# A pre-activation convolution on eight cores: the second image in three strips of 64 rows, with row differences nested twice

## Chip, cores and metric

The kernel runs on all 8 cores of one Trainium2 chip. Each core takes two of the 16 images and works alone; no core waits for another. The time is the device time of the slowest core, in microseconds.

## What is computed

```python
def _gn(v, G=32, eps=1e-5): ...            # group norm, two channels in a group
def _forward(x, w1, b1, w2, b2, lk_filter, fusion_w, fusion_b):
    F_att, F_idt = x[:, :16], x[:, 16:]
    pooled = F_att.mean(axis=(2, 3))
    h1 = gelu(pooled @ w1.T + b1)
    k = (h1 @ w2.T + b2).reshape(B, 16, 3, 3)      # a 3x3 filter for each image and channel
    out_dk = sum(xp[:, :, i:i + H, j:j + W] * k[:, :, i, j] ...)
    out_lk = conv(F_att, lk_filter, 13x13, padding 6)
    out = concatenate([out_lk + out_dk, F_idt])
    return einsum('bchw,oc->bohw', out, fusion_w) + fusion_b
x = x + _forward(_gn(x), ...)              # x is 16 x 64 x 192 x 192, float32
```

## The kernel before

**Convolution.** The 13 by 13 filter and the 3 by 3 filter of the image are one filter on the first 16 channels. The rows of an image lie in blocks of `PH = 4`, and 128 partitions hold 2 columns by 4 rows by 16 channels. An output block row needs four input block rows, each with four column shifts `m`. Both sides are split in a high and a low fp16 half, so one block of weights is three matmuls: high by high, low by high, high by low. Two tricks of differences save products: even and odd columns are formed from three (`XE`, `XS`, `XO`), and even and odd block rows from three (`JA`, `JB`, `JAB`). Together these are 9 products per strip, each of 8 blocks (7 in the three `XO` products, where two half-filled blocks are packed in one, `pair_rows`, `wq`), 207 matmuls of 192 columns. A strip is 32 rows, an image has T = 6 strips and the core S = 12. Strips 0 and 1 are computed directly, without differences, in 288 matmuls of 384 columns, while the weights of the rest are made.

**Supply of a strip.** SyncE (its queue is SP) loads the raw rows (`load_raw`). ScalarE normalises them (`normalise`, L640) and takes the odd columns (`odd_columns`, L663); GpSimd subtracts columns and rows (`differences`, L527 to L532); ScalarE rounds to the high half (`split_high`, L690 and L691), GpSimd forms the low half (`split_low`, L566). TensorE waits for it at the strip's start (`z_ready`).

**Joining.** ScalarE scales product 0 (`share`, L700). VectorE adds the others to it in order (`add_product`, L993); it can't start on a strip before `share`. ScalarE copies the sums of a strip into the tiles of x (`place`, L709), four copies for each of two halves.

**Fusion.** Each tile of 16 rows of x sits in one of `R = 10` slots. A unit is 4 rows of x in two halves, 384 columns: TensorE multiplies it with the 1x1 filter (`fuse`, L1304, fp32, two passes) and VectorE writes it back with bias and residual (`evacuate`, L1015). There are 96 units. TensorE has two banks for them, so unit g waits for the evacuation of unit g - 2. `FUSE_STEP` says how many units stand in a strip, and `fusions` spreads them between its products. After a tile's last unit SP loads the next residual (`rest`), stores the tile and refills a slot.

**Statistics.** Group norm needs sums over a whole image before its first use: VectorE reads six chunks of the 16 channels (`chunk_statistics`, L844) and 12 tiles of the others (`tile_statistics`, L851, three instructions a tile). Three small matmuls on TensorE (`x_group_of`, `x_all_of`, `x_bias_of`; for the 16 channels `att_group_of`, `att_all_of`, `hidden_of`) stand between the products, and each waits for VectorE.

All engines run an order that is written out in the code: each instruction waits where it stands, and what is behind it on its engine waits too.

Of the kernel before, what the change touches and what calls it, by code (L numbers as in the profile page):

```python
# [32 lines left out]
ATT = 16  # L33
# [11 lines left out]
NR = 4  # L45
NQ = 2 * NR
ROWS = NQ * PH
T = H // ROWS
S = B * T
NP = NR * NW  # L50
ZR = NR + 1
ZI = 2 * ZR + 1
ZC = 4 * MW

# [24 lines left out]
JA, JB, JAB = 0, 1, 2  # L79
XE, XS, XO = 0, 1, 2  # L80

PRODUCTS = [(JAB, XS), (JAB, XE), (JAB, XO), (JA, XS), (JB, XS), (JA, XE), (JA, XO), (JB, XE), (JB, XO)]
NK = len(PRODUCTS)


PAIR = 2
FUS_BANKS = 2


FUSE_STEP = (NQ, 0, NQ, 3 * NQ // 2, 3 * NQ // 2, NQ)  # L90
FUSE_FIRST, FUSE_LATER = 5, 2
# [12 lines left out]
def mids_order(image):  # L104

    return (JAB, JA, JB) if image else (JA, JB, JAB)


def pair_done(s, k):

    return NK * s + 1 + max(other for other in range(NK) if other // PAIR == k // PAIR)


def fusions(s):

# [1317 lines left out]
```

## Time and profile before

| | |
|---|---|
| median of 3 runs | 333.1 us (333.08 to 333.86) |
| the profiled execution | 333.08 us, slowest core's span 331.3 us |
| spans of the eight cores | 328.5 to 331.3 us, clock 0.995 to 1.000 |
| TensorE busy | 294.3 us, 89% of the span |
| VectorE, ScalarE, GpSimd busy | 203.4, 193.5, 137.9 us |
| moved by DMA | 55.78 MB, mean 168 GB/s |

The profile is of the slowest core, and its span is 1.8 us shorter than that execution's time. In a row, PE is TensorE, PEld its weight load, DVE is VectorE, ACT ScalarE, POOL GpSimd, SPq the queue of SyncE. A number with L is a line of the kernel. Matmuls overlap in their records, so the mean duration of one is not the distance between two.

### The profile page before, as it was taken

What the parts mean: (1) busy time and instruction counts of PE and PEld (TensorE: products, weight loads), DVE (VectorE), ACT (ScalarE), POOL (GpSimd) and SP (SyncE); (2) the same over time, 40 slices, a digit from 0 to 9 for tenths busy, and PEclk for the clock granted to TensorE, in tenths of its full rate; (3) what the DMA queues carried; (4) which work ended last, traced back from release to release, by engine and by line L of the source; (5) the groups of instructions that cost most, each with busy time, mean ns of one, the idle gap of its engine ahead of it and who ended that gap; (6) DMA issues with size and microseconds to landing.
All of it is one profiled execution on the core that took longest, in us unless ns stands there. A gap on an engine that the chain in (4) does not pass through costs nothing.

```text
span 331.3 us, 6675 instructions; the slowest of 8 cores (328.5 to 331.3 us)
## 1 busy us (share of the span) xinstructions
PE 294.3 (89%) x2584; PEld 239.8 (72%) x2584; DVE 203.4 (61%) x410; ACT 193.5 (58%) x238; POOL 137.9 (42%) x87
## 2 busy tenths in 40 slices
PE   0134999999979988999999999999999999999993
PEld 0022465557967866978888888999888888889871
DVE  1667989998768166565568798622653552552563
ACT  1019958696489583990893983877948546031020
POOL 4030206875353727499418617537175335000000
PEclk9999999999999999999999999999999999999998
DMA  6999999599265794589689999994048744444446
GB/s 149 301 304 169 175 212 231 101 202 175 61 144 130 187 175 121 144 213 244 190 184 190 300 203 178 242 191 82 2 122 201 178 122 121 119 122 121 119 119 192
DMA packets 42544, 55.78 MB, mean 168 GB/s; under 512 B 4496, under 2 KB 40464, under 8 KB 42512
## 3 DMA queue, kind: packets, MB, share of 16 engines
q1 hardware_dynamic: 41264, 53.78, 74.0%
q10 hardware_dynamic: 1248, 1.57, 1.6%
q8 instruction: 21, 0.34, 0.4%
q14 instruction: 11, 0.09, 0.1%
HBM read 36.46 MB, written 18.87 MB: 167 GB/s over the span
## 4 chain that ended last, share of the span: by engine, by line
PE 77%; ACT 6%; POOL 5%; DVE 5%; DMA 3%; issue 2%; SPq 0%; DVEq 0%; ACTq 0%
PE conv L1232 46%; PE fus L1304 16%; PE conv L1258 12%; DMA xr<-in_x 3%; POOL z_lo L566 3%; PE fus L1258 2%; ACT z_f L640 2%; DVE a_stats L844 1%; POOL zd L532 1%; ACT zx L649 1%; ACT z_hi L691 1%; DVE zx L954 1%; ACT xr L709 1%; POOL zx L527 0%; POOL zx L528 0%
## 5 line engine op out<-in xcount | busy, mean ns | idle before, releaser
L1232 PE MATMUL conv<-z_lo,w_hi 128*128 128x192 f16 (+1 forms) x660 | 163.1, 247 | 0.0
L1232 PE MATMUL conv<-z_hi,w_lo 128*128 128x192 f16 (+1 forms) x660 | 163.1, 247 | 0.0
L1232 PE MATMUL conv<-z_hi,w_hi 128*128 128x192 f16 (+1 forms) x660 | 163.0, 247 | 0.0
L709 ACT ACTIVATE xr<-y 32x384 f32<-32x384 f32 x92 | 50.6, 550 | 70.1 <-DVE y L993 67.8
L1304 PE MATMUL fus<-xr,wx 128*128 128x384 f32 x188 | 72.1, 496 | 4.6 <-DVE xr L1015 4.4
L1232 PEld LDWEIGHTS conv<-z_lo,w_hi 128*128 128x128 f16 x660 | 64.4, 98 | 12.2 <-issue 12.1
L1015 DVE SCALAR_TENSOR_TENSOR xr<-fus,bias,rest 128x384 f32<-128x384 f32 x94 | 56.7, 613 | 24.6 <-PE fus L1304 22.2
L1232 PEld LDWEIGHTS conv<-z_hi,w_hi 128*128 128x128 f16 x660 | 64.8, 98 | 7.2
L1232 PEld LDWEIGHTS conv<-z_hi,w_lo 128*128 128x128 f16 x660 | 64.4, 98 | 0.0
L640 ACT ACTIVATE z_f<-z_f,shf,scl 64x2112 f32<-64x2112 f32 (+2 forms) x28 | 46.3, 1667 | 0.3
L851 DVE BATCH_NORM_STATS2 x_stats<-xr 96x6 f32<-96x512 f32 x72 | 44.2, 673 | 2.8 <-DMA xr<-in_x 2.7
L1304 PEld LDWEIGHTS fus<-xr,wx 128*128 128x128 f32 x188 | 31.2, 190 | 15.9 <-issue 6.3
L527 POOL TENSOR_TENSOR zx<-z_f,zx 128x539 f32<-128x539 f32 x10 | 16.0, 1600 | 56.7 <-ACT zx L663 56.6
L993 DVE SCALAR_TENSOR_TENSOR ab<-conv,cscale,s 128x192 f32<-128x192 f32 x20 | 8.2, 416 | 40.6 <-ACT s L700 27.5
L532 POOL TENSOR_TENSOR zd<-zx 128x735 f32<-128x735 f32 x20 | 31.9, 1614 | 0.8
L566 POOL TENSOR_TENSOR z_lo<-zx,z_hi 128x735 f16<-128x735 f32 x10 | 16.2, 1620 | 37.3 <-ACT z_hi L691 37.3
L566 POOL TENSOR_TENSOR z_lo<-zd,z_hi 128x735 f16<-128x735 f32 x20 | 31.3, 1586 | 0.0
L1258 PE MATMUL conv<-z_hi,w_hi 128*128 128x384 f16 (+1 forms) x80 | 27.3, 341 | 4.2 <-DVE z_lo L959 4.2
L1258 PE MATMUL conv<-z_lo,w_hi 128*128 128x384 f16 (+1 forms) x80 | 27.2, 340 | 0.0
L1258 PE MATMUL conv<-z_hi,w_lo 128*128 128x384 f16 (+1 forms) x80 | 27.2, 340 | 0.0
L993 DVE SCALAR_TENSOR_TENSOR y<-conv,cscale,y 128x192 f32<-128x192 f32 x40 | 15.7, 411 | 16.3 <-PE conv L1232 16.1
L993 DVE SCALAR_TENSOR_TENSOR y<-conv,cscale,ab 128x384 f32<-128x384 f32 x20 | 12.3, 616 | 12.0 <-PE conv L1232 8.7
(139 smaller groups left out, 309.1 us busy)
## 6 DMA issues: line engine op xcount, KB each, us to landing
xr<-in_x SPq DMA_DIRECT2D x60, 288.0 KB, 8.6
out<-xr SPq DMA_DIRECT2D x44, 288.0 KB, 3.7
rest<-in_x SPq DMA_DIRECT2D x48, 96.0 KB, 2.8
out<-xr SPq DMA_DIRECT2D x44, 96.0 KB, 3.6
z_f<-in_x SPq DMA_DIRECT2D x28, 132.0 KB, 7.7
xr<-in_x SPq DMA_DIRECT2D x6, 384.0 KB, 11.6
att_in<-in_x SPq DMA_DIRECT2D x6, 384.0 KB, 10.2
xr<-in_wbase SPq DMA_DIRECT2D x1, 1024.0 KB, 13.8
```

What stands on the lines that cost most here:

```text
L527: engine.tensor_tensor(zx[:, XE, :, :], z_f[:, s % 2, :, 0:ZC:4], odd, ALU.subtract)
L532: last = engine.tensor_tensor(zd[:, j, :, :, :], zx[:, :, 2 * j:2 * j + 2 * ZR - 1:2, :], zx[:, :, 1:ZI:2, :], ALU.subtract)
L566: last = engine.tensor_tensor(z_lo[:, s % 2, j, :, :, :], at, z_hi[:, s % 2, j, :, :, :], ALU.subtract)
L640: last = nc.scalar.activation(dst, src, ACT.Identity, bias=shift, scale=scale)
L649: last = nc.scalar.activation(zx[a:b, XS, r0:r1, 1 - ix:MW - ix], z_f[a - 64 * ix:b - 64 * ix, 1, r0:r1, 5 - 2 * ix:5 - 2 * ix + 4 * NW - ...
L709: last = nc.scalar.activation(dst, src, ACT.Copy)
L851: last = nc.vector.bn_stats(x_stats[0:XIDT, 3 * (index % TILES) + h, :], xr[0:XIDT, n % R, 512 * h:512 * h + 512])
L993: nc.vector.scalar_tensor_tensor(out=dst, in0=in0, scalar=cscale[:, 0:1], in1=src, op0=ALU.mult, op1=ALU.add).then_inc(post, 1)
L1015: nc.vector.scalar_tensor_tensor(out=xr[:, load_of(i) % R, cols], in0=fused(g), scalar=bias[:, image:image + 1], in1=rest[:, i % 2, cols], ...
L1232: ins = nc.tensor.matmul(dst[:, :, n0:n1], w, z, start=(first and i == 0 and n == 0), stop=(last and i == len(some) - 1 and n == 2))
L1258: ins = nc.tensor.matmul(dst[:, :, n0:n1], w, z[:, e, by:by + NQ, n0 + m:n1 + m], start=(first and i == 0 and n == 0), stop=(last and i == ...
L1304: nc.tensor.matmul(fused(g), wx[:, image, :], xr[:, n % R, HALF * (u % TA):HALF * (u % TA) + HALF], start=True, stop=True).then_inc(fuse_d ...
```

## The change

Strips 0 to 5 (the first image) stay 32 rows high. The second image has three strips of 64 rows, numbers 6 to 8. In these the differences of rows are nested once more: 27 products (three groups `JAB`, `JA`, `JB` by nine `MEMBERS`), each of four blocks (one for each `m`). The packed blocks go, so the three `XO` products of strips 2 to 5 have 8 blocks again. Weights of the new sums are made by GpSimd, ScalarE and VectorE during strips 3 to 6. To make room the tiles have `R = 8` slots, image 1's raw rows one buffer instead of two, and several buffers share memory. The residual comes in three grains of two units. The sums `y` of the narrow strips have two buffers.

```diff
-NR = 4
-NQ = 2 * NR
-ROWS = NQ * PH
+ROWS = 64
+NB = ROWS // PH
+NS = NB // 4
...
+DIRECT = 2
+NARROW = 2 * H // ROWS
+S = NARROW + H // ROWS
...
-R = 10
+R = 8
...
-FUSE_STEP = (NQ, 0, NQ, 3 * NQ // 2, 3 * NQ // 2, NQ)
+FUSE_SPAN = {2: ((0, 8, 6, NM),), 3: ((8, 12, 2, NM),), 4: ((20, 12, 2, NM),), 5: ((32, 8, 2, NM),),
+             6: ((40, 8, 5, 23),), 7: ((48, 8, 21, NK),), 8: ((56, 24, 2, 20), (80, 8, 20, NK))}
...
+EDGES_AT = {(3, 3): NARROW - 1, (4, 3): NARROW, (6, 20): S - 1}
+STATS = {(5, 1), (5, 3), (5, 5), (5, 7), (6, 3), (6, 6), (6, 9), (6, 12), (6, 15), (6, 18), (7, 2), (7, 4)}
+A_CHUNKS = {(2, 0): (0, 1), (2, 4): (2, 3), (2, 7): (4, 5)}
...
+X_GROUP, X_ALL, X_BIAS = ((2, 2), (7, 9)), ((2, 3), (7, 13)), ((2, 4), (7, 20))
...
+A_GROUP, A_ALL, H_SUM = (3, 0), (3, 2), (3, 5)
+A_DEV, A_VAR, A_SCALES, H_PRE, H_KERNEL = (3, 1), (3, 3), (3, 4), (3, 6), (3, 8)
+WHOLES_LOW = {(4, 2): (0,), (4, 3): (1,), (4, 4): (2,)}
+FIRST_ROWS = (5, 3)
+MIDS_LOW = {(5, 0): ("S",), (5, 1): ("ABS",), (5, 6): ("AB",), (6, 2): ("A",), (6, 6): ("B",)}
...
+            def load_wholes(j):
+
+                if j:
+                    sp.wait_ge(wholes_sum, 1)
...
+            for n in range(5, TILES):
+                load_x(n)
+            load_raw(sp, 4)
+            for m in range(GRAINS):
+                load_grain(m)
+            for k in range(2):
+                load_chunk(sp, 1, k)
...
+                    if i == 2:
+                        load_wholes(1)
+                    if i == TPS:
+                        load_raw(sp, NARROW)
+                    if i in (2 * TPS - 1, 2 * TPS + 1):
+                        load_raw(sp, NARROW + 2 - i // 2 % 2)
...
+                if s == NARROW:
+                    load_x(load_of(3 * TPS - 1) + R)
...
+            def steps(s, jj):
...
+                nc.gpsimd.tensor_tensor(zt[:, a, P0, :, :, :], before, mid, ALU.subtract)
+                nc.gpsimd.tensor_tensor(zt[:, a, P1, :, :, :], behind, mid, ALU.subtract).then_inc(z_diff, 1)
...
+            place_narrow(NARROW - 1, 1)
+            mids_high_of(1, "B")
+            high(NARROW, 2)
+            share(NARROW)
+            high(NARROW + 1, 0)
+            normalise_both(NARROW + 2)
...
+            def multiply(s, k):
+
+                j, (p, e) = GROUPS[k // NM], MEMBERS[k % NM]
+                dst = product(s, k).rearrange("p (r n) -> p r n", r=NS)
+                for m in (0, 1, -1, 2):
```

A pair (s, k) in these tables is strip s behind product k. Of the orders, three places matter.

**VectorE ahead of strip 2.** These rows run from the statistics of the first image's last tiles to the start of its group norm; `x_st` is the mean and variance, `a_stats` are chunks of the second image. Before:

```order
L851 BN_STATS x_stats<-xr 96x6 x15
L917 BN_AGGR x_st<-x_stats 96x2
L972 SCALAR_TENSOR_TENSOR y<-conv,cscale,ab 128x192 x2
L972 SCALAR_TENSOR_TENSOR y<-fus,cscale,ab 128x192 x2
L844 BN_STATS a_stats<-att_in 128x6 x2
L921 TENSOR_TENSOR x_st<-x_st,small 96x1
```

Now:

```order
L1205 BN_STATS x_stats<-xr 96x6 x15
L1283 BN_AGGR x_st<-x_stats 96x2
L1335 SCALAR_TENSOR_TENSOR y<-conv,cscale,sab 128x192 x2
L1335 SCALAR_TENSOR_TENSOR y<-fus,cscale,sab 128x192 x2
L1198 BN_STATS a_stats<-work 128x6 x4
L1287 TENSOR_TENSOR x_st<-x_st,small 96x1
```

Two chunks instead of one stand ahead of the step to which `x_all_of` on TensorE answers. They are read from `work`, which SP loads behind the tiles.

**SP in strips 3 and 4.** These are its DMAs from the store of tile 2 on; `work<-in_wbase` is `load_wholes(1)`, `z_f` the raw rows of strip 6, `rest` the grains:

```order
L593 DMA out<-xr 16x4x384 x2
L572 DMA xr<-in_x 48x4x384 x2
L607 DMA work<-in_wbase 128x2x256 x2
L586 DMA rest<-in_x 16x2x384 x4
L593 DMA out<-xr 48x4x384 x2
L593 DMA out<-xr 16x4x384 x2
L572 DMA xr<-in_x 48x4x384 x2
L586 DMA rest<-in_x 16x2x384 x4
L593 DMA out<-xr 48x4x384 x2
L593 DMA out<-xr 16x4x384 x2
L572 DMA xr<-in_x 48x4x384 x2
L462 DMA z_f<-in_x 16x17x192 x2
```

The weight load and the raw load are new at these places; each waits for GpSimd with the grains behind it.

**ScalarE from strip 5's end to strip 6's `share`.** The row on `sab` is `share`, x4 of `xr<-y` are one `place`, `w_hi` weights of the second image:

```order
L992 ACTIVATE z_hi<-zv 128x588
L993 ACTIVATE z_hi<-zt 128x1176
L1011 ACTIVATE xr<-y 32x4x48x2 x4
L897 ACTIVATE w_hi<-wf,wscale 128x3x256
L1011 ACTIVATE xr<-y 32x4x48x2 x4
L897 ACTIVATE w_hi<-wf,wscale 128x3x256
L992 ACTIVATE z_hi<-zv 128x588
L993 ACTIVATE z_hi<-zt 128x1176
L1003 ACTIVATE sab<-conv,cscale 128x192
```

Before, at the seam of the images, it had a `place`, a weight, two of `z_hi`, a `place`, a weight and then `share`. Now a second `z_hi` pair stands between, and the first of these rows waits for the end of strip 5's products.

## Rows read from the trace of the kernel before

**Rows 1.** The page: busy us, share of the span, instructions.

```profile
PE 294.3 (89%) x2584; PEld 239.8 (72%) x2584; DVE 203.4 (61%) x410; ACT 193.5 (58%) x238; POOL 137.9 (42%) x87
```

**Rows 2.** The chain in order of time: start, us, what (strips 2 and 9).

```profile
80.57 5.79 PE conv L1232 x69
...
88.50 0.11 PE small L1203 x2
...
259.10 1.32 PE fus L1304 x4
```

**Rows 3.** Waits: who for whom, total us, times, longest.

```profile
PE fus L1304 <- DVE xr L1015: 4.4, 4, 1.7
```

**Rows 4.** SP in time; DMAs from 61.2 (x10), from 190 (x4): KB, us to landing.

```profile
61.25 6.63 SPq L436 DMA_DIRECT2D xr<-in_x  x10
...
xr<-in_x SPq DMA_DIRECT2D x10, 288.0 KB, 9.9
...
xr<-in_x SPq DMA_DIRECT2D x4, 288.0 KB, 5.1
```

**Rows 5.** VectorE in time, ahead of and in strip 2.

```profile
81.46 1.88 DVE L851 BATCH_NORM_STATS2 x_stats<-xr 96x6 f32<-96x512 f32 x3 [1.16 <-DMA xr<-in_x]
83.38 1.12 DVE L917 BATCH_NORM_AGGREGATE x_st<-x_stats 96x2 f32<-96x216 f32 x1
85.90 1.01 DVE L844 BATCH_NORM_STATS2 a_stats<-att_in 128x6 f32<-128x384 f32 x2
```

**Rows 6.** The page, DMA issues: KB each, median us to landing.

```profile
out<-xr SPq DMA_DIRECT2D x44, 288.0 KB, 3.7
rest<-in_x SPq DMA_DIRECT2D x48, 96.0 KB, 2.8
```

**Rows 7.** ScalarE in time, strips 2 and 3.

```profile
89.11 2.22 ACT L709 ACTIVATE xr<-y 32x384 f32<-32x384 f32 x4
91.36 0.83 ACT L690 ACTIVATE z_hi<-zx 128x735 f16<-128x735 f32 x1
92.10 1.41 ACT L691 ACTIVATE z_hi<-zd 128x1470 f16<-128x1470 f32 x1
99.30 4.33 ACT L640 ACTIVATE z_f<-z_f,shf,scl 64x2112 f32<-64x2112 f32 x2
103.66 1.19 ACT L663 ACTIVATE zx<-z_f 128x539 f32<-128x539 f32 x1
```

**Rows 8.** Groups by line: count, busy us, mean ns.

```profile
L1015 DVE SCALAR_TENSOR_TENSOR xr<-fus,bias,rest 128x384 f32<-128x384 f32 x94 | 56.7, 613 | 24.6 <-PE fus L1304 22.2
L532 POOL TENSOR_TENSOR zd<-zx 128x735 f32<-128x735 f32 x20 | 31.9, 1614 | 0.8
L993 DVE SCALAR_TENSOR_TENSOR y<-conv,cscale,y 128x192 f32<-128x192 f32 x40 | 15.7, 411 | 16.3 <-PE conv L1232 16.1
L993 DVE SCALAR_TENSOR_TENSOR y<-conv,cscale,ab 128x384 f32<-128x384 f32 x20 | 12.3, 616 | 12.0 <-PE conv L1232 8.7 <-ACT xr L709 2.4
L624 ACT ACTIVATE w_hi<-wf,wscale 128x768 f16<-128x768 f32 x6 | 5.4, 928 | 1.8 <-DVE wf L1080 1.7
```

**Rows 9.** GpSimd: the second column subtraction as a group by line, and once in time (strip 5).

```profile
L528 POOL TENSOR_TENSOR zx<-z_f,zx 128x539 f32<-128x539 f32 x10 | 17.8, 1782 | 0.0
...
176.87 3.38 POOL L528 TENSOR_TENSOR zx<-z_f,zx 128x539 f32<-128x539 f32 x1
```

**Rows 10.** TensorE in time: first long products, and a wait in strip 2.

```profile
30.28 0.52 PE L1258 MATMUL conv<-z_lo,w_hi 128*128 128x384 f16 x1
30.60 0.52 PE L1258 MATMUL conv<-z_hi,w_lo 128*128 128x384 f16 x1
...
35.81 0.33 PE L1258 MATMUL conv<-z_hi,w_lo 128*128 128x384 f16 x1
35.97 0.33 PE L1258 MATMUL conv<-z_hi,w_hi 128*128 128x384 f16 x1
...
97.88 0.88 PE L1304 MATMUL fus<-xr,wx 128*128 128x384 f32 x2 [1.72 <-DVE xr L1015]
```

More of the change, by code:

```diff
@@ L60 @@
 TPS = ROWS // TROWS
-R = 10
+UNITS = TA * TPS
+R = 8
 STORES = 4
-EARLY = ((10, 11), (10, 11, 4, 5))
-LOADS = [(b, i, early) for b in range(B) for early, tiles in ((True, EARLY[b]), (False, range(TILES))) for i in tiles]
+GRAINS = 3
+GRAIN = 2 * HALF
+EARLY = (8, 9, 10, 11)
+LOADS = [(b, i, early) for b in range(B) for early, tiles in ((True, EARLY), (False, range(TILES))) for i in tiles]
 XIDT = 2 * IDT
@@ L424, in load_x @@
             def load_x(n):
-                image, tile, _ = LOADS[n]
+                image, tile, early = LOADS[n]
                 if n >= R:
@@ L498, in _ @@
-                done = [u for units in fusions(s) for u in units if u[1] % TA == TA - 1]
-                tiles = [TPS * fs + u // TA for fs, u in done]
-                for i in tiles:
-                    store(i)
-                for i in tiles:
-                    n = load_of(i) + R
-                    if n < len(LOADS):
-                        load_x(n)
-            for odd in range(2):
-                for i in range(TPS * (S - 1), TPS * S):
-                    store_rows(sp, i, odd, (idt_parts[0], att_parts[0]))
+                    load_raw(sp, 5)
@@ L599, in _ @@
+            pool.wait_ge(edge_loaded, 32)
             for j in range(2):
@@ L822, in _ @@
-            place(S - 1, 1)
-            for odd in range(2):
-                for i in range(TPS * (S - 1), TPS * S):
-                    store_rows(act, i, odd, (idt_parts[1], att_parts[1]))
+                            place_narrow(1, 1)
+                    if k in (3, 4) and s < NARROW - 1:
+                        normalise(s + 2, 4 - k)
+                    if k == 5 and s < NARROW - 1:
+                        odd_columns(s + 2)
+                    if k == 3 and s == 3:
+                        att_root_of(1)
@@ L827, in _ @@
+            x_root_of(1)
+            high(NARROW + 2, 0)
+            place_half(NARROW + 1, 0)
+            high(NARROW + 2, 1)
+            share(NARROW + 2)
+            place_half(NARROW + 1, 1)
+            high(NARROW + 2, 2)
+            place_half(S - 1, 0)
+            place(S - 1, 1, 0)
+            place(S - 1, 1, 1)
+            for at in range(UNITS // 2, UNITS, 2):
+                last_store(act, at, at // 2 % 2, last_stored[1], (idt_parts[1], att_parts[1]))
         @block.vector
@@ L1224, in multiply @@
[L1224 to L1232 removed]
+                    hi, lo = weights(j, p, e, m)
@@ new lines, in multiply_direct @@
+            def multiply_direct(d, e, some, first, last):
+                dst = direct_bank(d, e).rearrange("p (i n) -> p i n", i=DQ)
+                for i, (m, by) in enumerate(some):
+                    n0, n1 = max(0, -m), min(NW, MW - m)
+                    hi, lo = weights((JA, JB)[by % 2], by // 2, e, m)
+                    for n, (w, z) in enumerate(((hi, direct(z_hi, d)), (hi, direct(z_lo, d)), (lo, direct(z_hi, d)))):
+                        ins = nc.tensor.matmul(dst[:, :, n0:n1], w, z[:, e, by:by + DQ, n0 + m:n1 + m],
```

1286 lines of the change are left out of this document (761 added, 525 removed).

## The prediction

> **What bounds the kernel now.** I read the busy line first: TensorE is busy 294.3 of 331.3 us, VectorE 203.4 [rows 1]. Then the chain in order of time: from 34 us on it is nearly all products and fusions [rows 2]. Then TensorE's waits: after its start it waits only for evacuations, 4.4 us in all [rows 3]. So the kernel is bound by the number of matmuls, and every matmul less is time, as long as the others deliver. The reader is to see two prices in [rows 2]: 69 matmuls in 5.79 us are 84 ns each, and a unit of fusion is 1.32 / 2 = 0.66 us.
>
> **What is removed.** Before: 10 strips x 207 = 2070 matmuls of 84 ns. After: 4 x 216 + 3 x 27 x 12 = 864 + 972 = 1836. The direct strips and the 96 units stay. 234 fewer x 84 ns = **19.6 us**. A product of a narrow strip lasts 24 x 84 = 2.0 us, of a wide one 1.0 us. Where the other engines keep up, the span is 331.3 - 19.6 = 311.7.
>
> I then followed what each engine must do ahead of TensorE. I find six places where TensorE comes first. I count each by the order of instructions and durations from rows; the durations of one kind are scaled by elements.
>
> **Strip 2, +6.0.** Behind the wait at 61.25 SP loaded five tiles (ten DMAs, 9.9 us to land), the last being read at 81.46; now, with 8 slots, seven wait there [rows 4, 5]. Five landed between about 68 and 81.5, so one takes 3.2 us and seven end at 88. Statistics (1.9) and aggregation (1.1) end at 91. Behind the tiles come raw rows, grains and the two chunks, another 5 us of traffic at the pace of the tiles: 93. VectorE stands two chunks (1.0 each, [rows 5]) before the step that `x_all_of` needs, so TensorE gets it at 94.6. It was there at 88.50 [rows 2]. Before, one chunk stood there and it had landed long ago. From here I call 94.6 T. Five products and 8 units later, at T + 15.6, strip 3 starts (call it U).
>
> **Strip 3, +3.9.** ScalarE after T: a `place`, a split, a `place` (2.2 each), normalising 4.3, odd columns 1.2 [rows 7]; GpSimd needs 2 x 1.6 + 2 x 1.6 for the differences [rows 8, 9]; then a split, a `place` and `share`. This ends at U + 8.7, 2 us earlier than before, since the packing's copies are gone. But now `att_dev` stands behind the first join, which waits for `share`, and `att_all_of` stands behind product 2, at U + 6.0: it gets its input at U + 9.6, and `hidden_of` waits another 0.3.
>
> **Strip 5 (and 4), +4.1.** The second chunk of work waits in a ring. ScalarE's root in strip 3 waits for the evacuation behind product 3, so odd columns of strip 5 end at U + 19, GpSimd's first static sum at U + 27.6. SP waits for it with `load_wholes(1)`, grain 9 behind it lands at U + 32.5, and VectorE's `kernel_of` ends at U + 36.4 (5 us late). GpSimd's second static sums end at U + 35.8, its tap weights at U + 41.3, and that frees the buffer of strip 6's raw rows, for which SP waits. They are 0.86 MB and land at about U + 49; normalising 17 of 19 rows twice (3.8 each) and odd columns (2.0) end at U + 58.8. Two weights (1.6, 0.9) and two `place` (2.2 each) follow: U + 65.7. Strip 5 started at U + 56.9 and its second unit, behind product 2 at U + 63.6, needs the second `place`: 2.1 us. `share`, a join, a weight, and a tile's statistics then stand before the first evacuation, which holds the third unit for another 1.7; strip 4 loses 0.3 to a grain.
>
> **Strip 6, +8.0.** This is the largest. `share` of strip 6 can't come before V + 9.8 (V its start): 1.9 + 2.2 + 0.9 + 2.2 + 0.9 + 1.9 + 0.4 on ScalarE, all behind the end of strip 5's products [rows 7, 8]. A late tile (its load is issued only after tile 7 is stored) makes it V + 11. Only then may VectorE start, and it has 33.5 us of work in this strip: joins 3.5 in group one and 2 x 5.3 in the others (192 columns 0.41, 384 columns 0.62, [rows 8]), 8 evacuations of 0.61, six tiles' statistics of 1.9, two weights and the edge rows. TensorE needs 27.2 + 8 x 0.66 = 32.5 us for it. It waits 1.1 at product 9 for the weights and then for evacuations, and ends the strip 8.0 late with VectorE about 4 us behind it.
>
> **Strip 7, +4.9.** The last tile of statistics takes the slot of tile 11. After its last unit come grains, store (3.1 to issue, 3.7 to land) and load (5.1 for four DMAs together, less than the 9.9 of ten, [rows 4]), then 1.9 and 1.1 of VectorE: 15.6 us from evacuation to `x_mean`. TensorE has 16 products between that unit and `x_group_of`, 16.1 us. So it waits as long as VectorE lags there, about 4.9.
>
> **Tail, +1.5.** Two grains of the last units are loaded when earlier ones are free: 0.8 to issue and 2.8 to land [rows 6], against 3.3 us of five units.
>
> **Back, -4.4.** The old waits for evacuations [rows 3] lie in strips 2 and 3, where the new waits give VectorE time.
>
> Sum: 331.3 - 19.6 - 4.4 + 6.0 + 3.9 + 4.1 + 8.0 + 4.9 + 1.5 = 335.7 us of span. That execution had 333.08 - 331.3 = 1.8 us around its span, and it is the median's equal, so 337.5 us, 1.3% slower than 333.1.
>
> **Costed at nothing.** GpSimd: a wide strip is 2 x 931 elements of columns, 2 x 1323 of rows, 6 x 588 of steps, 5292 of low halves. By 3.0 ns and 2.2 ns an element (1.61 us for 735, [rows 8]; about 1.60 for 539 strided, which is the group of ten without the slow one, (17.8 - 3.38) / 9, [rows 9]) that is 5.5 + 5.8 + 7.7 + 10.9 = 29.9 us against TensorE's 32.5: it is hidden, with 2.6 us to spare, and if that cover goes each us is paid in strips 7 and 8. The same subtraction once lasted 3.38 [rows 9]. VectorE was then in an operation with two SBUF inputs. The Trainium skill, GPSIMD Engine Reference, Specifications, says that the two engines share their SBUF interface and contend when VectorE runs an instruction with two SBUF inputs. By that rule the joins, one of whose inputs is in PSUM, would leave GpSimd alone, and the sum stays; if every operation on GpSimd took as long as the slow row, a strip would be 62 us and the kernel 60 us slower. I take the fast rows, as the group's sum leaves room for one slow one in ten.
>
> **The rivals.**
> - *Supply keeps up* (0.15). All six waits are hidden. For it: TensorE's waits are 4.4 us now with the same pattern of tables. Against it: each wait above follows from an order. Then 311.7 + 1.8 = 313.5.
> - *VectorE is free in strip 6* (0.17). Waits of strips 6 and 7 don't occur, as `share` comes early enough: 337.5 - 12.9 = 324.6. It decides where VectorE begins strip 6: by V + 3 its 33.5 us end with TensorE's 32.5. Against it are the nine instructions of ScalarE ahead of `share`.
> - *The clock falls after the long waits* (0.10). Early, products of 384 columns came 0.32 us apart, from 35.8 on 0.16 [rows 10]: the first is the 1.2 GHz level, the second 2.4. The slow ones followed an idle engine, and 16 of them cost 16 x 0.15 = 2.4 us; the wait of 1.72 us in strip 2 [rows 10] did no such thing. Waits of 6.0 and 4.9 us lie beyond it. Then 337.5 + 2 x 2.4 = 342.3. This is the rule of the Trainium skill, TensorE: Matmul & The Clock Gate, What's actually happening: an idle array falls to the lower clock and needs work to come back. I don't put it in the sum, since no row shows it in mid-kernel.
> - My forecast, waits about as reckoned, 0.45: 331 to 341 with its own errors (the traffic's pace in strip 2 moves T by 3 us either way). The rest, 0.13, is other mixtures.
>
> **Range and chances.** 325 to 344: below lie the first rival, above the clock together with a GpSimd that is late. Within 0.3% is 332.1 to 334.1, about what a measurement of this kernel can't tell from no change. Faster: both first rivals, 0.32; same 0.11; slower 0.57.
>
> **What would show it.** Of the profile after: products of 84 ns, 1836 of them; TensorE idle at `x_all_of` in strip 2 by 3 to 8 us with chunk statistics released by DMA; at `att_all_of`; at the units of strip 5 behind ScalarE's `place`; VectorE without a gap from `share` of strip 6 on, and TensorE's units waiting for it; a wait at `x_group_of` in strip 7. It is wrong if the tiles land before 85, if `share` of strip 6 ends early, or if GpSimd releases TensorE in strips 7 and 8.

## The result: 354.2 us, 6.1% slower

The changed kernel takes 354.2 us (median of 10 runs, 351.9 to 357.5) against 333.7 for the kernel before (12 runs); the ratio is 1.061, with a 95% interval of 1.059 to 1.064. The prediction said 337.5 us, with a range of 325 to 344. The sign was right and the size was not: +20 us where +4.4 was forecast. The profiled execution took 354.2 us, with a span of 352.4, against the forecast's 335.7; the sections below add up this span.

### The profile page after: what moved, and what is told of

Same layout as the page of the kernel before. It is cut to its first block and busy times, and to the rows that moved or that the text cites. A ratio compares the mean times of both kernels' runs of the same rounds, so it can differ in the third digit from the quotient of the medians.

```text
span 352.4 us, 6232 instructions; the slowest of 8 cores (345.3 to 352.4 us)
## 1 busy us (share of the span) xinstructions
PE 287.3 (82%) x2350; PEld 225.4 (64%) x2350; DVE 235.1 (67%) x458; ACT 167.2 (47%) x196; POOL 168.2 (48%) x100
## 5 line engine op out<-in xcount | busy, mean ns | idle before, releaser
L1674 PE MATMUL fus<-xr,wx 128*128 128x384 f32 x188 | 78.5, 519 | 13.3 <-DVE xr L1416 13.1
L1603 PE MATMUL conv<-z_hi,w_hi 128*128 128x192 f16 (+1 forms) x324 | 81.7, 252 | 4.9 <-DVE w_lo L1259 3.8
L1416 DVE SCALAR_TENSOR_TENSOR xr<-fus,bias,rest 128x384 f32<-128x384 f32 x94 | 56.4, 612 | 39.2 <-DMA rest<-in_x 19.8
L1603 PE MATMUL conv<-z_lo,w_hi 128*128 128x192 f16 (+1 forms) x324 | 81.6, 252 | 0.0
L1603 PE MATMUL conv<-z_hi,w_lo 128*128 128x192 f16 (+1 forms) x324 | 81.5, 252 | 0.0
L1616 PE MATMUL conv<-z_hi,w_lo 128*128 128x192 f16 (+1 forms) x288 | 72.7, 253 | 0.0
L1616 PE MATMUL conv<-z_lo,w_hi 128*128 128x192 f16 (+1 forms) x288 | 72.7, 252 | 0.0
L1616 PE MATMUL conv<-z_hi,w_hi 128*128 128x192 f16 (+1 forms) x288 | 72.7, 252 | 0.0
L1205 DVE BATCH_NORM_STATS2 x_stats<-xr 96x6 f32<-96x512 f32 x72 | 44.7, 676 | 22.1 <-DMA xr<-in_x 22.1
L1674 PEld LDWEIGHTS fus<-xr,wx 128*128 128x128 f32 x188 | 31.4, 198 | 25.6 <-DVE xr L1416 12.9
L926 ACT ACTIVATE z_f<-z_f,shf,scl 64x2112 f32<-64x2112 f32 (+3 forms) x14 | 30.0, 2156 | 24.2 <-DMA z_f<-in_x 24.0
L1603 PEld LDWEIGHTS conv<-z_hi,w_hi 128*128 128x128 f16 x324 | 32.7, 101 | 11.6 <-issue 5.7
L1603 PEld LDWEIGHTS conv<-z_lo,w_hi 128*128 128x128 f16 x324 | 32.4, 100 | 9.2 <-issue 9.1
L1603 PEld LDWEIGHTS conv<-z_hi,w_lo 128*128 128x128 f16 x324 | 32.3, 100 | 0.2
L1616 PEld LDWEIGHTS conv<-z_lo,w_hi 128*128 128x128 f16 x288 | 28.8, 100 | 5.6 <-issue 5.4
L1616 PEld LDWEIGHTS conv<-z_hi,w_hi 128*128 128x128 f16 x288 | 29.2, 101 | 3.5 <-issue 0.3
L1644 PE MATMUL conv<-z_hi,w_hi 128*128 128x384 f16 (+1 forms) x80 | 27.1, 339 | 4.2 <-DVE z_lo L1325 4.2
L1616 PEld LDWEIGHTS conv<-z_hi,w_lo 128*128 128x128 f16 x288 | 28.8, 100 | 0.1
L1392 DVE SCALAR_TENSOR_TENSOR y<-conv,cscale,y 128x384 f32<-128x384 f32 (+1 forms) x48 | 22.8, 512 | 7.6 <-PE conv L1603 5.9
```

Of the source, the lines that this page charges most:

```text
L926: last = nc.scalar.activation(dst, src, ACT.Identity, bias=shift, scale=scale)
L1205: last = nc.vector.bn_stats(x_stats[0:XIDT, 3 * (index % TILES) + h, :], xr[0:XIDT, n % R, 512 * h:512 * h + 512])
L1392: nc.vector.scalar_tensor_tensor(out=dst, in0=in0, scalar=cscale[:, 0:1], in1=src, op0=ALU.mult, op1=ALU.add).then_inc(post, 1)
L1416: nc.vector.scalar_tensor_tensor(out=xr[:, load_of(first_tile(fs) + tile) % R, cols], in0=fused(g), scalar=bias[:, image:image + 1], in1=g ...
L1603: ins = nc.tensor.matmul(dst[:, :, n0:n1], w, z, start=(m == 0 and n == 0), stop=(m == 2 and n == 2))
L1616: ins = nc.tensor.matmul(dst[:, :, n0:n1], w, z, start=(i == 0 and n == 0), stop=(i == len(some) - 1 and n == 2))
```

## The profile after

The page of the changed kernel, busy us (share) and count, and the groups of products by line (count, busy, mean ns), to compare with [rows 1]:

```profile
PE 287.3 (82%) x2350; PEld 225.4 (64%) x2350; DVE 235.1 (67%) x458; ACT 167.2 (47%) x196; POOL 168.2 (48%) x100
...
L1603 PE MATMUL conv<-z_lo,w_hi 128*128 128x192 f16 (+1 forms) x324 | 81.6, 252 | 0.0
...
L1616 PE MATMUL conv<-z_hi,w_lo 128*128 128x192 f16 (+1 forms) x288 | 72.7, 253 | 0.0
```

3 x 324 + 3 x 288 = 1836 products: the 234 fewer are there. In the chain that ended last a product of a 64-row strip lasts 1.00 us for 12 matmuls, 84 ns each, as the 69 in 5.79 did [rows 2]. The 19.6 us were saved. Against them stand TensorE's waits. Of before there were four, 4.4 us [rows 3]; in the changed kernel these are the ones of 0.9 us and more from strip 2 on, in order of time (start, us, what, and in brackets the idle time ahead of it and its releaser):

```profile
89.50 0.48 PE L1580 MATMUL small<-x_st,cst 96*96 96x1 f32 x2 [3.39 <-DVE x_st L1283]
94.29 0.33 PE L1584 MATMUL small<-x_st,cst 96*96 96x4 f32 x2 [0.93 <-DVE x_st L1288]
119.65 0.51 PE L1570 MATMUL small<-a_st,cst 128*128 128x4 f32 x3 [2.08 <-DVE a_st L1223]
132.99 0.39 PE L1575 MATMUL small<-pw,cst 128*128 128x8 f32 x2 [0.99 <-DVE pw L1237]
166.63 0.88 PE L1674 MATMUL fus<-xr,wx 128*128 128x384 f32 x2 [3.77 <-DVE xr L1416]
185.97 0.91 PE L1674 MATMUL fus<-xr,wx 128*128 128x384 f32 x2 [1.44 <-DVE xr L1416]
202.76 0.24 PE L1603 MATMUL conv<-z_hi,w_hi 128*128 128x192 f16 x1 [2.09 <-DVE w_lo L1259]
214.97 0.24 PE L1603 MATMUL conv<-z_hi,w_hi 128*128 128x192 f16 x1 [1.68 <-DVE w_lo L1259]
219.08 1.65 PE L1674 MATMUL fus<-xr,wx 128*128 128x384 f32 x2 [2.94 <-DVE xr L1416]
232.95 1.65 PE L1674 MATMUL fus<-xr,wx 128*128 128x384 f32 x2 [2.99 <-DVE xr L1416]
263.65 0.48 PE L1580 MATMUL small<-x_st,cst 96*96 96x1 f32 x2 [5.42 <-DVE x_st L1283]
```

With the others they make 31.1 us after 79 us. Behind six of them the clock fell. The same kernel by stretches (us, busy time and count of each engine, granted clock, DMA share, GB/s):

```profile
89.50:93.40 3.90, 3.86 (x26) 3.40 (x26) 2.87 (x8) 1.70 (x2) 0.00 (x0) 0.59 0.35 116
94.30:96.70 2.40, 2.36 (x26) 2.13 (x26) 2.17 (x8) 1.80 (x4) 0.00 (x0) 1.00 0.87 289
...
263.00:269.00 6.00, 5.35 (x47) 5.14 (x48) 5.13 (x12) 5.84 (x12) 5.23 (x2) 0.72 0.01 3
```

A clock of 0.59 over 3.9 us is 3.2 us at the 1.2 GHz level, so 1.6 us of work were lost; the six stretches add up to 19.6 us at that level, 9.8 us lost. So the span is made up as 331.3 - 19.6 - 4.4 + 31.1 (waits) + 9.8 (clock) + 3.0 (the tail, from the end of the last product, is 14.4 us instead of 11.4) = 351.2. A wait of 0.8 us in the tail is in two of these terms, so some 2 us stay unexplained.

Where in time the loss lies is told by the first products of the strips (counted in TensorE's time order, 207, 216 or 324 matmuls a strip; of profiled executions):

| kernel | strip 2 starts | second image starts | last product starts | strips 2 to 5 | second image |
|---|---|---|---|---|---|
| before | 80.4 | 183.4 | 319.7 | 103.0 | 136.3 |
| changed | 79.9 | 202.8 | 337.8 | 122.9 | 135.0 |
| best order (last but one experiment) | 78.8 | 193.0 | 316.7 | 114.2 | 123.7 |

The first image's strips take 20 us more, 3.0 of it for 36 more matmuls (the packing given up). The second image has 270 matmuls fewer, 22.6 us, and gives back 21 of them: from first product to first product strip 6 takes 44.3 us and strip 7 41.5, where 32.5 each would do. What holds strips 6 and 7 is seen in the chain that ended last, followed through SP (start, us, what; strips 6 and 7):

```profile
207.78 0.54 DVE xr L1416
...
216.69 12.74 DMA xr<-in_x
...
232.37 0.54 DVE xr L1416
232.92 0.31 SPq L586
...
233.74 1.80 SPq L593
...
238.14 0.41 SPq L572
...
238.60 4.72 DMA xr<-in_x
...
243.96 1.26 DVE x_stats L1205 x2
...
246.90 0.62 DVE xr L1416
...
248.36 1.41 SPq L593
...
252.81 4.91 DMA xr<-in_x
...
262.47 1.14 DVE x_st L1283
...
263.65 0.48 PE small L1580 x2
```

It is a ring, and TensorE isn't in it: VectorE evacuates a tile's last unit (L1416), SP loads grains and stores the tile (L586, L593), SP loads the next tile into a slot (L572), the tile lands, VectorE takes its statistics (L1205), and only behind these, in its own order, come the next evacuations. A lap is about 14 us (232.4 to 246.9). The one before it took 24.6 us (207.8 to 232.4): its tile stood on SP behind the raw rows of strip 8 and took 12.74 us to land beside them. VectorE, with 67% of the span busy, stood still in it.

## The experiments

Each kernel is the changed kernel with the edit shown, or the kernel that its expectation names with more edits; its time is a median, and the ratio is to the kernel before on the same chip. Starts of strips and waits are of one profiled execution each.

### The clock, and what hides behind it

```diff
+            def busy(n, dst=None):
+                for _ in range(n):
+                    nc.tensor.matmul(small[:, 64:64 + NP] if dst is None else dst[:, 0:NP], tap_cols[:, 0:128], tap_cols[:, 128:128 + NP], start=True, stop=True)
...
+BUSY_AFTER = {(2, 2): 36, (3, 2): 20, (7, 9): 56}
+BUSY_AHEAD = {28: 40, 42: 30, 45: 30}
```

> Products whose result nobody reads (128 x 192 fp16, 84 ns each at the upper clock) stand ahead of the six waits behind which the changed kernel ran at the 1.2 GHz level: 36 ahead of x_group_of in strip 2, 20 ahead of att_all_of, 40 ahead of the unit behind product 6 of strip 4, 30 ahead of each of two units in strip 6, 56 ahead of x_group_of in strip 7. They only fill time in which TensorE waited. Theory 1, the clock is paid in full: the six stretches hold 19.6 us at half the clock, so 9.8 us are lost; filled, the granted clock is above 0.99 and the time 354 - 9.8 = 344. Theory 2, the clock falls but in strips 6 and 7 the other engines set the pace, so that only the three stretches before strip 6 are paid: 354 - 4.9 = 349, with longer waits in strips 6 and 7. Theory 3, the low clock does not come from the idle engine: granted clock 0.966 as before, 354 or more.

Measured: 351.4 us, ratio 1.055 (1.053 to 1.058). The median clock of a die is 0.991 instead of 0.961, and the stretch around x_group_of in strip 7 runs at 1.00:

```profile
257.00:263.00 6.00, 4.88 (x60) 4.65 (x58) 5.84 (x12) 5.83 (x12) 6.00 (x4) 1.00 0.00 0
```

Yet only 2.8 us are gained. Strips 2 to 5 take 119.5 instead of 122.9 us, the second image 135.2 instead of 135.0. This is theory 2, though 2 us short of its 349: the low clock came from the idle engine, it is paid in the early strips, and filling the waits of strips 6 and 7 gains nothing there. That something else sets the time of these strips is what the next runs are about.

### What holds strips 6 and 7

```diff
-                dve.wait_ge(x_loaded[n % R], load_count(n))
+                late = index >= TILES + 4
+                if not late:
+                    dve.wait_ge(x_loaded[n % R], load_count(n))
...
+                    at = cst[0:XIDT, 0:512] if late else xr[0:XIDT, n % R, 512 * h:512 * h + 512]
```

> The last eight tile statistics of the second image read 512 columns of the constants instead of their tile, without waiting for it (their values are left out of that image's group norm). VectorE's work stays as it is, 1.9 us a tile. Theory A, as predicted: from share on, VectorE's 33.5 us of work limit strip 6. Then the waits of strip 6 stay and only the wait of strip 7 (5.4 us, and 1.7 of low clock) goes: 354 - 7 = 347. Theory B, the ring: VectorE stands in strips 6 and 7 waiting for tiles (1.9, 4.5, 3.0 and 5.4 us), which wait for stores, which wait for evacuations that stand behind it. Then these waits go, and with them TensorE's waits of 3.0, 0.7 and 5.4 us and two stretches of low clock: 354 - 9 - 3.3 = 342 or less.

Measured: 345.8 us, ratio 1.034 (1.030 to 1.037), 8.4 less. The time alone lies nearer to theory A's 347 than to B's 342. The strips decide: theory A leaves strip 6 as it is, but it takes 38.3 us instead of 44.3, and strip 7 39.2 instead of 41.5. VectorE's work is the same, its waiting for tiles is not, and `share` stands where it stood: theory B. It is short of its number partly because strip 6 now begins with a wait of 4.0 us instead of 2.1.

```diff
             place_narrow(NARROW - 1, 1)
+            share(NARROW)
             mids_high_of(1, "B")
             high(NARROW, 2)
-            share(NARROW)
```

> share of strip 6 stands ahead of a weight and of the pair for the third group on ScalarE (0.9 + 1.9 us), nothing else is moved. Theory A, VectorE's work from share on limits strip 6: 2.8 us earlier, and perhaps a stretch of low clock (1.7) less: 351 to 350. Theory B, the ring through the tiles limits it: the wait of TensorE at the unit behind product 9 (2.9 us) gets shorter, but the tiles do not come earlier than their stores allow, and the later waits grow: 353 to 354.

Measured: 352.3 us, ratio 1.059 (1.055 to 1.064): between the two theories, and not distinguishable from the changed kernel's 1.061.

```diff
                         if s == NARROW - 1:
+                            share(NARROW)
                             mids_high_of(1, "A")
...
             high(NARROW, 2)
-            share(NARROW)
```

> share of strip 6 stands right behind the first place of strip 5 on ScalarE, ahead of the second place, two weights and the pair for the third group: 2.2 + 1.9 + 1.9 us = 6 us earlier than in the changed kernel (V + 6 instead of V + 12.2). Theory A, VectorE's work from share on limits strips 6 and 7: 354 - 6 - 1.7 (one low clock) = 346. Theory B, the ring of the tiles limits them: TensorE's wait behind product 9 goes, but VectorE's waits for tiles grow by what it gained: 352. Moving share by 2.8 us gave 1.9 us.

Measured: 353.3 us, ratio 1.061 (1.055 to 1.068): nothing gained by a `share` that is 7 us earlier (205.75 instead of 212.58). ScalarE's row, the row of VectorE that took the gain away, and under it the same row of the changed kernel:

```profile
205.75 0.42 ACT L1003 ACTIVATE sab<-conv,cscale 128x192 f32<-128x192 f32 x1
...
227.47 1.88 DVE L1205 BATCH_NORM_STATS2 x_stats<-xr 96x6 f32<-96x512 f32 x3 [7.59 <-DMA xr<-in_x]
```

```profile
229.45 1.88 DVE L1205 BATCH_NORM_STATS2 x_stats<-xr 96x6 f32<-96x512 f32 x3 [4.46 <-DMA xr<-in_x]
```

TensorE's first wait of strip 6 shrank from 2.94 to 1.50 us, and its second grew from 2.99 to 6.51. So a late `share`, on which my term for strip 6 rested, does not set its length. The next run changes only the order of loads on SP.

```diff
-                    if i in (2 * TPS - 1, 2 * TPS + 1):
-                        load_raw(sp, NARROW + 2 - i // 2 % 2)
                     for n in AFTER.get(i, ()):
                         load_x(n)
+                    if i in (2 * TPS - 1, 2 * TPS + 2):
+                        load_raw(sp, NARROW + 2 - i // 2 % 2 if i == 2 * TPS - 1 else NARROW + 2)
```

> On SP the raw rows of strip 8 (0.86 MB) no longer stand ahead of the loads of two tiles in strip 6, but a tile later; everything else is as in the changed kernel. Theory B, the ring: VectorE's longest wait in strip 6 (4.5 us, a tile that took 12.7 us to land beside the raw rows) shrinks by 3 to 4, TensorE's wait of 3.0 us and the low clock behind it (1.6) go: 354 - 4.6 = 349.5. Theory A, the work of VectorE: 354. Rival of both: the raw rows then collide with the next tile and the wait is only moved: 354.

Measured: 357.0 us, ratio 1.072 (1.070 to 1.075), slower, where 349.5 was expected. The wait at 233 us is gone as foreseen, but a new one of TensorE stands in strip 7, for GpSimd:

```profile
258.83 0.34 PE L1603 MATMUL conv<-z_hi,w_hi 128*128 128x192 f16 x1 [5.06 <-POOL z_lo L793]
```

The raw rows of strip 8, which strip 8 needs 40 us later, are normalised by ScalarE ahead of strip 7's high halves. What stands behind a late load in an order matters, not when its own strip begins.

```diff
-             6: ((40, 8, 5, 23),), 7: ((48, 8, 21, NK),), 8: ((56, 24, 2, 20), (80, 8, 20, NK))}
+             6: ((40, 8, 4, 14),), 7: ((48, 8, 21, NK),), 8: ((56, 24, 2, 20), (80, 8, 20, NK))}
...
+                    for n in AFTER.get(i, ()):
+                        load_x(n)
                     if i in (2 * TPS - 1, 2 * TPS + 1):
                         load_raw(sp, NARROW + 2 - i // 2 % 2)
-                    for n in AFTER.get(i, ()):
-                        load_x(n)
...
                         if s == NARROW - 1:
+                            share(NARROW)
                             mids_high_of(1, "A")
...
             high(NARROW, 2)
-            share(NARROW)
```

> Three edits in strip 6: share right behind the first place (as in the run beside it); the loads of two tiles ahead of the raw rows of strip 8 on SP, at the same unit; and the eight units of the strip spread over products 4 to 13 instead of 5 to 22, so that their tiles are stored and reloaded earlier. Theory B, the ring of the tiles (evacuation, store, load, statistics, evacuation) limits strips 6 and 7: VectorE's waits for tiles there (12.8 us in three) fall under 4, TensorE's waits of 3.0 and 5.4 us and the low clock behind both go: 354 - 12 = 342. Theory A, VectorE's work: no more than share alone gives. Rival: ScalarE's second place is not ready for the early units, and the wait only moves: 350.

Measured: 342.3 us, ratio 1.028 (1.024 to 1.032), 12 us less, as theory B said. Strip 6 takes 38.8 us instead of 44.3 and strip 7 34.7 instead of 41.5. VectorE's waits for tiles over the whole kernel, changed kernel first, then this one (us, times, longest):

```profile
DVE x_stats L1205 <- DMA xr<-in_x: 22.1, 10, 5.4
```

```profile
DVE x_stats L1205 <- DMA xr<-in_x: 5.9, 6, 2.1
```

Three edits of order are worth more than half of what the change lost. `share` alone had given nothing; how the 12 us divide between the tiles ahead of the raw rows and the earlier units is not shown, as neither was run alone (the run before held the raw rows back a tile longer).

### Strips 2 to 5

VectorE waited in strips 3 and 4 for grains, each issued behind a load that waits on SP. The largest, with SP's rows for it (raw rows of strip 6, then the grains) and ScalarE's wait for these raw rows:

```profile
155.74 1.79 SPq L462 DMA_DIRECT2D z_f<-in_x  x4
157.57 1.84 SPq L586 DMA_DIRECT2D rest<-in_x  x4
```

```profile
165.86 1.14 DVE L1416 SCALAR_TENSOR_TENSOR xr<-fus,bias,rest 128x384 f32<-128x384 f32 x2 [5.37 <-DMA rest<-in_x]
```

```diff
-                    load_wholes(0)
...
-                    if i == 2:
-                        load_wholes(1)
-                    if i == TPS:
-                        load_raw(sp, NARROW)
...
                         share(s)
+                        if s == 3:
+                            load_wholes(0)
...
                         wholes_high_of(2)
+                        load_raw(act, NARROW)
...
                         place_narrow(s, 0)
+                        if s == 3:
+                            load_wholes(1)
```

> Three loads that wait on SP for other engines with the grains behind them (load_wholes(0), load_wholes(1), the raw rows of strip 6) are issued by ScalarE instead, at places where it has nothing urgent. Theory G, SP's order is the cause in strips 3 to 5: in the changed kernel VectorE waited there for grains 4.4, 4.0 and 5.4 us, each issued right behind one of these loads. Then these waits go, TensorE's waits of 2.1 and 3.8 us and two stretches of low clock (3.3) with them, kernel_of comes 4 us earlier and with it the raw rows of strip 6: strip 6 starts 9 to 13 us earlier than the 200.4 of the changed kernel, 354 - 10 = 344. Rival R, three grains of two units are too short a look-ahead whatever stands ahead of them: VectorE's waits for grains stay above 8 us in all and the time is 352 or more. Rival L, the time gained by strip 6 is given back there and in strip 7, as it was when the waits were filled with products: 350.

Measured: 361.9 us, ratio 1.088 (1.082 to 1.093), slower by 8. Up to strip 5 theory G holds: strip 4 has no wait, and strip 5 starts at 166.6 instead of 175.0. But then the raw rows, issued at 154.3, are in ScalarE's hands only at 172.1, 18 us later, where SP's (155.7 to 165.3) took 10:

```profile
154.32 3.44 ACTq L462 DMA_DIRECT2D z_f<-in_x  x4
...
186.23 1.62 PE L1674 MATMUL fus<-xr,wx 128*128 128x384 f32 x2 [13.45 <-issue]
```

They shared the DMA engines with SP's tiles and stores (DMA share over 1.0 from 158 to 171 us), and TensorE waited 13.5 us; the clock stood at the 1.2 GHz level from 175.8 to 192.9. The next run, with the raw rows back on SP and the weight loads still on ScalarE, had them in ScalarE's hands in 9.4 us again (155.80 to 165.15). In the changed kernel, while SP waited, nothing else could be issued: its wait had kept the engines free for the raw rows. The Trainium skill, DMA: Bandwidth & Descriptors, Queues, rings and completion order, says that a DMA engine takes its queues in turn; the 10 and 18 us agree with this.

```diff
                 load_grain(m + GRAINS)
+                if i == TPS + 1:
+                    load_raw(sp, NARROW)
                 load_grain(m + 1 + GRAINS)
...
-                    if i == TPS:
-                        load_raw(sp, NARROW)
```

(with `load_wholes` on ScalarE as above)

> Only strips 3 to 5 differ from the changed kernel. The two weight loads (load_wholes) are issued by ScalarE, as in the run before; the raw rows of strip 6 stay on SP, whose other loads then wait behind them, but stand behind one grain instead of ahead of it. Theory G (grains stand behind waiting loads on SP, and the raw rows need the DMA engines for themselves): VectorE's waits for grains in strips 3 and 4 (13.8 us in all) fall under 5, and the raw rows land within 10 us as in the changed kernel, not in 18 as on ScalarE's queue; strip 6 starts 7 to 9 us earlier; strips 6 and 7 stay as they are: 354 - 8 = 346. Rival: the raw rows are slow because the grains get free of them, on whichever queue; then strip 5 gets the wait of the run before (13 us), and the time is 355 to 362.

Measured: 356.9 us, ratio 1.072 (1.069 to 1.075), no gain but 1% of loss (its profiled execution, 353.7 us, is its fastest). VectorE's wait shrank and strip 5 started at 169.7, 5 us earlier; then TensorE waited 5.9 us in strip 5, and strip 6 started at 202.7, as in the changed kernel (202.8). Strips 4 and 5 are set by the raw rows of strip 6, as the prediction had it: TensorE's unit waits for a `place` that stands behind their normalising on ScalarE. Moving that wait to another strip gives nothing; the raw rows must come earlier. The next run does that on GpSimd (`mids_of_second()` ahead of `static_sums(1)`), and has the edits of strip 6 too.

> The edits of the run beside it, the three of strip 6 (share, tiles ahead of raw rows, units over products 4 to 13), and on GpSimd the sums for the second image's filter ahead of the second static sums, so that the buffer of strip 6's raw rows is free some 5 us earlier. If the losses of strips 2 to 5 and of 6 and 7 are separate: 342 (the three edits of strip 6) - 8 (grains) - 3 (raw rows, start of strip 6) = 331. If strip 6 is again bound by VectorE and by grains: 335 to 338.

Measured: 338.2 us, ratio 1.016 (1.012 to 1.020). The raw rows are issued at 151.7 instead of 155.8, and strip 6 starts at 198.5. So some 15 of 20 us are had back, not the 23 that the sum of the parts promised: strips 2 to 5 still take 119.0.

### Further orders

All of the edits for strip 6, all three loads on ScalarE, and the small matmuls later:

> The edits of the two other runs together (loads on ScalarE, strip 6), and the three small matmuls of group norm one product later in strip 2 and up to three products later in strip 7. If the losses are separate ones, each paid at its own place: strips 2 to 5 give 10 us, strips 6 and 7 some 12, the small matmuls 3 in strip 2: 354 - 25 = 329, 1% under the kernel before. If one gain is swallowed by the next bound (the ring through SP, or VectorE's sum of work): 337 to 342.

Measured: 354.9 us, ratio 1.066 (1.059 to 1.073). The raw rows on ScalarE's queue cost strip 5 13.4 us again, and that swallowed the rest.

> As the run beside it, and further: the raw rows of strip 8 stand on SP behind a grain of strip 6 (VectorE waited 5.3 us for one there), and the three small matmuls of the first group norm stand one product later in strip 2. If both places are paid in full: 3 to 5 us less than the run beside it, 327. If the raw rows of strip 8 then come too late for ScalarE, which normalises them ahead of strip 7's high halves: 3 to 5 us more than it.

Measured: 340.2 us, ratio 1.021 (1.017 to 1.024); strip 6 gained 1.8 us (36.9 instead of 38.7), and strip 7 lost 1.8, as ScalarE ended the normalising of strip 8 no earlier (235.1 us instead of 233.2). The later small matmuls cost: strip 2 took 1.0 us less, strip 3 2.6 more (34.7 instead of 32.1), with a wait of 3.1 instead of 2.1 at `att_all_of`.

```diff
-A_CHUNKS = {(2, 0): (0, 1), (2, 4): (2, 3), (2, 7): (4, 5)}
+A_CHUNKS = {(2, 3): (0, 1), (2, 5): (2, 3), (2, 7): (4, 5)}
...
-A_DEV, A_VAR, A_SCALES, H_PRE, H_KERNEL = (3, 1), (3, 3), (3, 4), (3, 6), (3, 8)
+A_DEV, A_VAR, A_SCALES, H_PRE, H_KERNEL = (3, 0), (3, 3), (3, 4), (3, 6), (3, 8)
```

(and `mids_high_of(1, "AB")` ahead of the normalising)

> The reordered kernel of the run before (338) with three more edits of order: in strip 2 VectorE takes the second image's first two chunks behind x_mix instead of ahead of x_dev; in strip 3 att_dev stands ahead of the first join instead of behind it; in strip 5 ScalarE makes the weights w_hi of JAB ahead of the normalising of strip 7. In the reordered kernel TensorE waited 2.2 us for x_all, 2.1 for att_all and 1.8 at the start of strip 6, and the clock fell behind the first two (1.6 each). If the losses of strips 2 to 5 are such queue positions, each paid in full: 338 - 2.2 - 2.1 - 1.8 - 3.2 = 329, faster than the kernel before. If instead the tiles, of which seven land behind strip 2's start, set the pace (their DMAs are the same), only 2 us come: 336.

Measured: 339.2 us, ratio 1.016 (1.013 to 1.020), no gain. The waits at `att_all_of` and at strip 6's start are gone, and strip 3 takes 28.1 us instead of 32.1; but strip 2 took 37.9 us instead of 31.0. SP loads a pair of chunks only when VectorE has read the one before, so the later place made the next pair late, and the evacuations behind it:

```profile
104.95 1.65 PE L1675 MATMUL fus<-xr,wx 128*128 128x384 f32 x2 [4.29 <-DVE xr L1417]
```

> As the run beside it, and the grains of the last eight units lie in the buffer of the raw rows, free by then, so that they are loaded in strip 8 and no unit of the tail waits for one. In the changed kernel VectorE waited 2.9 us for the last grain, behind which the last stores start. If the tail is set by that: 2.5 us less than the run beside it (327). If the last stores themselves, issued one by one, set the end: no difference.

Measured: 339.5 us, ratio 1.018 (1.015 to 1.021), the same. In the profiled executions the time from the start of the last product to the end is 13.5 us instead of 14.4, so about 1 us of the 2.5 is had, less than a median shows.

The last two kernels keep what was paid. They load the first chunks on SP ahead of raw rows and grains, and normalise strip 8 behind `high(7, 1)`.

> The reordered kernel (338) with what the last two runs showed to be paid and without what was not: att_dev ahead of the first join of strip 3 (2.1 us of wait and 1 of low clock), the weights of JAB ahead of the normalising of strip 7 (1.8), the two chunks back at their old place on VectorE, but their loads on SP ahead of raw rows and grains (2), the raw rows of strip 8 behind a grain and their normalising behind the second pair of strip 7 (2), the last grains in the free buffer (1). If each is paid: 338 - 9 = 329, faster than the kernel before (333). If the image's seam takes the early gains back as it did each time before: 335.

Measured: 332.7 us, ratio 0.996 (0.992 to 0.999): 22 us less than the changed kernel and hardly under the one before. Strip 2 takes 27.1 us, image 2 123.7 instead of the 136.3 of before. What is left lies in strips 5 and 6, 32.2 and 40.6 us long. ScalarE is late there:

```profile
169.54 1.07 PE L1698 MATMUL fus<-xr,wx 128*128 128x384 f32 x2 [2.48 <-issue]
...
202.28 0.91 PE L1698 MATMUL fus<-xr,wx 128*128 128x384 f32 x2 [2.41 <-ACT xr L1017]
```

In strip 6 the DMA engines, too, were busy throughout (share 1.03 from 193.0 to 233.6 us); whether they bind there is not shown.

> As the run beside it, with 20 products that nobody reads ahead of x_group_of and 10 ahead of x_all_of in strip 2, so that the clock does not fall there. Where the waits are about 2 us each the clock costs up to 1.6 each: 0 to 3 us less than the run beside it.

Measured: 334.1 us, ratio 0.999 (0.996 to 1.002). The edit stood at the wrong place to win anything: without it the clock had fallen in strip 2 on one core of eight, and at the seam, about 171 us, on three; with it, at the seam on seven.

## Why the prediction was wrong

Several steps missed. Of the 16.7 us by which the span exceeds the forecast, some 5 arose before strip 6, 6 in it, 4 in strip 7, 1 in strip 8 and 1.5 in the tail, while strip 2 began 0.5 earlier. By its own steps:

- **What is removed, 19.6.** Right: 1836 products at 84 ns.
- **Strip 2, +6.0.** Right in size: `x_all_of` came at 94.29, foreseen 94.6. The wait itself stood mostly one matmul earlier, 3.4 us at `x_group_of` for the seventh tile, and 0.9 at `x_all_of`, with the chunks released by DMA.
- **Strip 3, +3.9.** 2.1 us at `att_all_of` and 1.0 at `hidden_of`. Shown to be the position: with `att_dev` ahead of the join the wait at `att_all_of` is gone.
- **Strips 5 and 4, +4.1.** 3.8 + 1.4 us. The chain through `kernel_of`, GpSimd and the raw rows was right, and 3 us later at its buffer (U + 44.5 instead of U + 41.3). I priced the grain in strip 4 at 0.3, and it cost 3.8; but as the run with the grain first shows, that time was only waited earlier for the same raw rows.
- **Strip 6, +8.0.** This is the step that failed: "VectorE without a gap" from a late `share` on, with its 33.5 us of work. V, the end of strip 5, was 202.76 - 2.09 = 200.7, where the terms of the sum give 183.4 + 3.0 + 6.0 + 3.9 + 4.1 - 4.4 = 196.0. `share` came at V + 11.9, foreseen V + 11 (the durations listed for it add up to 10.4, not to the 9.8 written beside them). But strip 6 lasted 46.4 us from V to 247.1, 13.9 over the 32.5 instead of 8.0, and not for the work: VectorE was busy 32.0 of the 46.4 and from `share` on it had no gap until 225 us; then it stood 4.46 and 2.96 us for tiles. 2.1 us were the wait at the strip's start for weights. An earlier `share` gave nothing; the same work without the waiting for tiles gave 8.4 us in strips 6 and 7; `share`, units and tile loads moved together gave 12. I had followed the path from evacuation to store, load and statistics once, for the last tile. It runs for each tile of these strips, with VectorE's own order closing it into a ring.
- **Strip 7, +4.9.** The wait was 5.4 at `x_group_of` as foreseen, from that same path; the strip lasted 41.5 us, 9.0 over. Strip 6's ring reached into it.
- **The clock.** A rival with 2 x 2.4 us and 0.10. It fell six times, 1.6 us each, also behind waits of 2.1 to 3.0 us, which I had not counted. This is the rule of the Trainium skill, TensorE: Matmul & The Clock Gate, What's actually happening, which I named and left out of the sum because no row of before showed it in mid-kernel; the rows after do. It was put at nothing in the sum, and before strip 6 that was wrong: with the waits filled strip 6 began at 198.6 instead of 202.8, most of the 5 us that were missing there. In the whole, 9.8 us in the trace were 2.8 in the time.
- **Tail, +1.5.** Mis-sized: 3.0 in the span.
- **Back, -4.4.** Right: no wait for an evacuation stands in strips 2 and 3.
- **GpSimd, nothing.** It released no wait of TensorE, as said. But the margin of 2.6 us was not there: it was busy 34.7 us while strip 6 ran, more than TensorE's 32.5, and this was hidden because the strip lasted 44.3.

The rival in which VectorE is free in strip 6 was priced 12.9 us under my sum, and the three edits of strip 6 gave 12. That the two numbers are near is chance: the rival's condition was an early `share`, which gave nothing. That the place to free is a ring of loads, not `share`, I did not see. Not shown is how much of the rest in strips 2 to 5 (114 against 103 us, of which 3.0 are the 36 matmuls of the packing given up) is due to 8 slots and how much to the small grains; neither was tried alone.

## What to carry to other kernels

When buffers shrink, follow each buffer's whole path from free to full once per use, through every queue, and see whether it comes back to the engine that it makes wait: such a ring sets the time, however idle all engines look. A wait that is removed in the middle of one moves to its next station, so measure the start of each later stage, not the wait. And a blocked queue may protect the transfer ahead of it; taking the block away gives the others the same DMA engines.

## What the runs showed of the hardware

On the slowest core of the changed kernel the clock fell to the 1.2 GHz level behind waits of 2.08, 2.94, 2.99, 3.39, 3.77 and 5.42 us, not behind those of 1.44, 1.68 and 2.09 us. Each time it cost about 1.6 us of work. So the length of a wait did not decide alone. On other cores of the same execution some of the low stretches lasted twice as long.

Raw rows are dear for the DMA engines. From 156 to 164 us, when they land, the engines are busy throughout and move 118 GB/s, in 1256 packets of 756 bytes on average; in the same kernel they reach 275 GB/s in 150 to 155, with tiles and stores, in 1040 packets of 1317 bytes. The busy time of 16 engines over the packets gives, as an estimate, 0.11 and 0.08 us a packet: a packet of little more than half the size took longer. The last two columns are the DMA share and GB/s:

```profile
156.00:164.00 8.00, 6.86 (x59) 5.26 (x56) 4.37 (x10) 0.00 (x0) 8.00 (x5) 1.00 1.05 118
```

```profile
150.00:155.00 5.00, 5.00 (x43) 4.00 (x42) 4.87 (x9) 0.97 (x2) 4.80 (x3) 1.00 1.01 275
```

The same subtraction on GpSimd took 4.15 us beside a VectorE operation with two SBUF inputs (`w_lo`, itself 2.85 instead of 1.82), and 2.63 beside statistics with one. The slow one overlapped `w_lo` for 1.7 us and lost 1.5; the one before it overlapped it for 1.2 us and lost nothing, while `w_lo` lost 1.0:

```profile
176.15 2.85 DVE L1259 SCALAR_TENSOR_TENSOR w_lo<-work,wscale,w_hi 128x1536 f16<-128x1536 f32 x1 [0.34 <-ACT w_hi L897]
```

```profile
174.73 2.66 POOL L755 TENSOR_TENSOR zx<-z_f,zx 128x931 f32<-128x931 f32 x1 [6.93 <-ACT zx L960]
177.34 4.15 POOL L756 TENSOR_TENSOR zx<-z_f,zx 128x931 f32<-128x931 f32 x1
...
205.09 2.63 POOL L756 TENSOR_TENSOR zx<-z_f,zx 128x931 f32<-128x931 f32 x1
```

The trace agrees with the rule of the Trainium skill, GPSIMD Engine Reference, Specifications, that the prediction cites. An operation with one input in PSUM did no harm: 588 elements of a low half took 1.26 us (at 207.68) beside an evacuation, and 2.56 (at 188.06) beside VectorE's own subtraction of rows, whose inputs are both in SBUF.
